# Second projection packed into the first columns, mixing begun at tile 4, and new splits of the layer norms and gate weights

**Trace summary.** One profiled execution on the slowest core, in us unless ns is written; L12 is line 12 of the kernel. 1 busy time (PEld: TensorE's weight loads), 2 busy tenths in 40 slices (PEclk: granted clock), 3 DMA queues, 4 the chain that ended last, 5 costly groups with the idle time before them and its releaser, 6 DMA issues.

```text
span 1074.8 us, 13196 instructions
## 1 busy us (share of the span) xinstructions
PE 1007.3 (94%) x4932; PEld 845.0 (79%) x4932; DVE 559.2 (52%) x1020; ACT 289.0 (27%) x546; POOL 171.8 (16%) x219
## 2 busy tenths in 40 slices
PE   4768999999999998999999999989999997999998
PEld 3657887888887996977777688658777996999886
DVE  4766668678755585875111544652377310124244
ACT  5465223123224242231212321130033310135300
POOL 8010101001002004031120000100520007046100
PEclk9879999999999998999999999989999998999999
DMA  8120312102102013121030455363442102012053
GB/s 311 41 74 5 82 27 87 47 16 74 46 14 92 3 47 102 48 88 70 19 103 13 128 180 178 131 216 115 155 147 94 67 1 79 1 40 59 1 182 143
DMA packets 47037, 89.30 MB, mean 83 GB/s; under 512 B 16484, under 2 KB 19920, under 8 KB 46952
## 3 DMA queue, kind: packets, MB, share of 16 engines
q1 hardware_dynamic: 38472, 59.76, 17.0%
q0 software_dynamic: 8480, 28.45, 8.6%
HBM read 63.94 MB, written 23.76 MB: 82 GB/s over the span
## 4 chain that ended last, share of the span: by engine, by line
PE 77%; DVE 10%; POOL 5%; ACT 4%; issue 3%; DMA 1%; POOLq 0%; DVEq 0%; SPq 0%; ACTq 0%
PE PS L1300 8%; PE PS L1302 8%; PE PS L1301 8%; PE PS L1408 8%; PE PS L1409 8%; PE PS L1410 8%; PE PS L1466 4%; PE PS L1468 4%; POOL ring L401 4%; PE PS L1339 3%; PE PS L1490 3%; PE PS L1489 3%; PE PS L1488 3%; PE PS L1534 2%; PE PS L1536 2%
## 5 line engine op out<-in xcount | busy, mean ns | idle before, releaser
L1300 PE MATMUL PS<-ring,act_t 128*128 128x512 f32 (+1 forms) x480 | 196.9, 410 | 4.4 <-POOL ring L401 4.4
L1302 PE MATMUL PS<-ring,act_t 128*128 128x512 f32 (+1 forms) x480 | 192.0, 400 | 0.0
L1301 PE MATMUL PS<-ring,act_t 128*128 128x512 f32 (+1 forms) x480 | 191.8, 400 | 0.0
L1408 PE MATMUL PS<-act_t,ring 128*128 128x416 f32 (+1 forms) x432 | 162.8, 377 | 14.7 <-POOL ring L401 12.1
L1409 PE MATMUL PS<-act_t,ring 128*128 128x416 f32 (+1 forms) x432 | 154.4, 357 | 0.0
L1410 PE MATMUL PS<-act_t,ring 128*128 128x416 f32 (+1 forms) x432 | 153.9, 356 | 0.0
L1300 PEld LDWEIGHTS PS<-ring,act_t 128*128 128x128 f32 (+1 forms) x480 | 90.9, 189 | 28.7 <-POOL ring L401 7.4
L1302 PEld LDWEIGHTS PS<-ring,act_t 128*128 128x128 f32 (+1 forms) x480 | 90.5, 188 | 22.8
L1301 PEld LDWEIGHTS PS<-ring,act_t 128*128 128x128 f32 (+1 forms) x480 | 90.9, 189 | 21.4 <-issue 0.5
L1408 PEld LDWEIGHTS PS<-act_t,ring 128*128 128x128 f32 x432 | 83.0, 192 | 22.7 <-POOL ring L401 15.3
L1409 PEld LDWEIGHTS PS<-act_t,ring 128*128 128x128 f32 x432 | 83.1, 192 | 4.4 <-issue 3.6
(11 more groups left out here) (185 smaller groups left out, 1719.6 us busy)
## 6 DMA issues: line engine op xcount, KB each, us to landing
stage<-in_wslices_dram POOLq DMA_DIRECT2D x60, 256.0 KB, 3.0
stage_x<-in_wslices_dram POOLq DMA_DIRECT2D x36, 256.0 KB, 3.1
xr<-x_d SPq DMA_DIRECT2D x27, 256.0 KB, 3.2
phin_d<-phiq SPq DMA_DIRECT2D x8, 625.0 KB, 3.2
xrow<-in_x_dram SPq DMA_DIRECT2D x9, 512.0 KB, 3.6
xh<-in_x_dram SPq DMA_DIRECT2D x18, 256.0 KB
x_d<-xh SPq DMA_DIRECT2D x18, 256.0 KB
x_d<-xr SPq DMA_DIRECT2D x18, 256.0 KB, 2.1
```

The costliest lines, as they stand in the source:

```text
L1300: pe.matmul(out_ap, node_rows(0, k, t), ring[:, slot(k0 + k), 0, :], start=(k == 0), stop=False)
L1301: pe.matmul(out_ap, node_rows(1, k, t), ring[:, slot(k0 + k), 0, :], start=False, stop=False)
L1302: ins = pe.matmul(out_ap, node_rows(0, k, t), ring[:, slot(k0 + k), 1, :], start=False, stop=(k == KD - 1))
L1408: pe.matmul(out_ap, w[0], x_t[:, 0, k, o:o + n], start=(k == 0), stop=False)
```

**Timings so far.**

- time, median of 3: 1076.46 us
- profiled execution, its own time: 1076.82 us
- its span: 1074.8 us
- mean granted TensorE clock: 0.972
- TensorE matmul busy: 1007.3 us (94%)
- TensorE weight loads busy: 845.0 us (79%)
- VectorE busy: 559.2 us (52%)
- ScalarE busy: 289.0 us (27%)
- GpSimd busy: 171.8 us (16%)
- chain that ended last: PE 77%, DVE 10%, POOL 5%, ACT 4%, issue 3%

**Task.**

```python
xn = layernorm(x)                                  # 1250 x 1024
h = xn @ W
gnn = relu(segment_sum(h[src] * norm[:, None], dst) + b)     # norm = dinv[src] * dinv[dst]
Q, K, V = (heads(xn @ Wc.T + bc) for c in "qkv")   # 16 heads of 64
phiQ, phiK = elu(Q) + 1, elu(K) + 1
S, Z = phiK.T @ V, phiK.sum(rows)
mix = ((phiQ @ S) / (phiQ @ Z + 1e-6)) @ Wo.T + bo
x = x + gnn + mix
y = layernorm(x)
h = silu(y @ w1.T * s1) * (y @ w2.T * s2)          # 512 wide
h = gelu(h @ h1.T * t1); h = gelu(h @ h2.T * t2)
return x + h @ w3.T * s3
```

**Modification.** It has these parts:

- The second half of h for tiles 0 to 7 goes into columns 0 to 511 of all eight operand rows. The queries are cut anew: sixteen pieces of 369 columns (512 to 1249, all eight rows) are split during the aggregation, sixteen of 256 columns after it, through four buffers.
- Mixing runs in the tile order 4 to 9, then 3 to 0. The first halves of tiles 4 and 5 come right after the aggregation, four operator units of the second half after each of them; then both halves of each tile in turn, with one load, one bias and one store of a full row for each tile. The gate's first slab takes the column chunks in the order 2, 1, 0.
- The first layer norm takes its statistics three tiles ahead instead of two, spread within the step; the edge list is cut into parts for steps 1 to 5; the first product of keys and values waits for half a tile of transposed rows; low halves of slices 3, 5 and 7 are made by VectorE, and GpSimd refills the first buffers after all eight.
- Gate slices 66 to 71 and 74 to 79 are split by ScalarE (high) and VectorE (low) instead of GpSimd, and from slice 72 on ten staging buffers are used instead of four.
- The last product waits for the pieces of its own tile's columns instead of all of them.

```diff
 LO_POOL = 10
 LO_DVE = 40
+SECOND = 72
+BY_HAND = (*range(66, 72), *range(74, 80))
+LO_FIRST = (3, 5, 7)
 WO_BUFS = 4
 PH_BUFS = 3
 XR_BUFS = 3
@@ -74,21 +77,29 @@
 
 
 
-PIECES = [(f + 4 * g, c) for g in range(2) for c in range(3) for f in range(4)]
-EARLY_PIECES = 12
+MIX_ORDER = [4, 5, 6, 7, 8, 9, 3, 2, 1, 0]
+EARLY = [(f, o, 369) for o in (512, 881) for f in range(KD)]
+LATE = [(f, o, 256) for o in (256, 0) for f in range(KD)]
+PIECES = EARLY + LATE
+LATE_BUFS = 4
 
 
 def pieces_of(t):
 
-    return range(2 * t, 2 * t + 2) if 2 * t < EARLY_PIECES else range(0)
+    return range(2 * t, 2 * t + 2) if t < len(EARLY) // 2 else range(0)
 
 
 def pieces_before(t):
 
-    return EARLY_PIECES + 4 * (1 + sum(t * P + rows(t) > CHUNKS[c][0] for c in (1, 2)))
-
-
-GATED = [(2 * s + f, c) for s in range(2) for c in range(3) for f in range(2)]
+    return len(EARLY) + (0 if t >= 4 else KD if t >= 2 else 2 * KD)
+
+
+def tile_of(i):
+    return i if i < NT else MIX_ORDER[i - NT]
+
+
+GATED = [(f, c) for c in (2, 1, 0) for f in range(2)] + [(2 + f, c) for c in range(3) for f in range(2)]
+
 
 
...
-    u += [("m", 1, p) for p in range(KD)]
-    u += [("mix", 0, t) for t in range(NT)]
-    u += [("mix", 1, t) for t in range(NT)]
+    for g in range(2):
+        u += [("mix", 0, MIX_ORDER[g])] + [("m", 1, 4 * g + p) for p in range(4)]
+    u += [("mix", 1, t) for t in MIX_ORDER[:2]]
...
             if t < NT - 2:
-                return act_t[0:rows(t), hl, 4:8, t * P:t * P + P]
+                k, o = 4 * (t % 2), t // 2 * P
+                return act_t[0:rows(t), hl, k:k + 4, o:o + P]
             return ring[0:rows(t), 4 + t - (NT - 2), hl, :].rearrange("p (a b) -> p a b", a=4)
+
+        def piece_in(i):
+
+            n = PIECES[i][2]
+            if i < len(EARLY):
+                return ph_in[:, i % PH_BUFS, 0:n]
+            j = (i - len(EARLY)) % LATE_BUFS
+            return ph_in[:].rearrange("p a b -> p (a b)")[:, n * j:n * j + n]
 
         def as_rows(ap, half):
...
 
         def stage_slot(n):
-            return n % STAGE_A if n < HI_ACT else n % STAGE_B
+            if HI_ACT <= n < SECOND:
+                return n % STAGE_B
+            return n % STAGE_A if n < HI_ACT else (n - SECOND) % STAGE_A
...
-            return uses[i:i + 1]
+            return [m for m in uses[i:i + 1] if not n < SECOND <= m or stage_slot(m) < STAGE_B]
 
...
+            def xr_load(j):
+                t, b = MIX_ORDER[j], j % XR_BUFS
+                if j >= XR_BUFS:
+                    sp.wait_ge(x2_stored[b], 16 * (j // XR_BUFS))
+                    sp.wait_ge(xn_ready, NT + j - XR_BUFS + 1)
+                sp.dma_start(xr[0:rows(t), b, :], xrows(x1_d, t)).then_inc(xr_in[b], 16)
...
+                if n >= KD:
+                    reload(n)
+
+            def reload(n):
                 for m in loads_freed_by(n):
                     pool.wait_ge(w_ready, n + 1)
                     load(m)
 
-            for n in range(8):
+            for n in range(KD):
                 weights(n)
             link(nc.gpsimd.memset(eps_sb, DEN_EPS))
             nc.gpsimd.memset(ones[:], 1.0).then_inc(consts, 1)
@@ -601,6 +631,8 @@
                            allow_small_or_imprecise_dtypes=True).then_inc(consts, 1)
             nc.gpsimd.iota(thr[:], [[WIN, NWIN]], base=0, channel_multiplier=0,
                            allow_small_or_imprecise_dtypes=True).then_inc(consts, 1)
...
+            wait_full(pool, UNIT["m", 1, KD - 1])
+            for n in range(HI_ACT, HI_ACT + 2):
+                weights(n)
+            for n in range(SECOND + STAGE_B, SECOND + STAGE_A):
+                load(n)
+            for n in range(HI_ACT + 2, len(slices)):
...
+                if step < 7:
+                    ln_root(step + 3)
...
             wait_full(act, UNIT["agg", 1, NT - 1])
+            for i in range(4):
+                ph_split(len(EARLY) + i)
             for p in range(KD):
-                if p < 4:
-                    ph_split(EARLY_PIECES + p)
                 m_out(1, p)
-            for i in range(EARLY_PIECES + 4, 3 * KD):
-                ph_split(i)
-            for t in range(NT):
-                ln_root(NT + t)
-                if t >= 1:
-                    transposed_hi(NT + t - 1)
-                ln_apply(NT + t)
+            for j in range(NT):
+                if j == NT - 1:
+                    act.wait_ge(w_ready, BY_HAND[0])
+                    for n in BY_HAND[0:6]:
+                        hi(n)
+                ln_root(NT + j)
+                if j >= 1:
+                    transposed_hi(NT + j - 1)
+                ln_apply(NT + j)
...
+                    act.wait_ge(w_ready, BY_HAND[6])
+                    for k in BY_HAND[6:]:
+                        hi(k)
                 wait_read(act, UNIT["b", f, c])
...
             ln_stats(1)
             transposed_lo(0)
+            weight_lo(dve, LO_FIRST[0])
             ln_finish(1)
-            edge_list_at = 2
+            for n in LO_FIRST[1:]:
+                weight_lo(dve, n)
+            dve.wait_ge(x_in[0], 32)
+            ln_stats(2)
+            edge_parts = {1: edge_keys, 2: edge_constants, 3: edge_ranges, 4: edge_scores, 5: edge_most, 8: edge_bounds}
...
-                if step < 8:
-                    dve.wait_ge(x_in[step % 2], 16 * ((step + 2) // 2 + 1))
-                    ln_stats(step + 2)
-                    ln_finish(step + 2)
                 if step < 9:
                     transposed_lo(step + 1)
-                if step == edge_list_at:
-                    edge_list()
-                if step == 8:
-                    edge_bounds()
+                if step == 0:
+                    ln_finish(2)
...
                 link(dve.tensor_tensor(kb[0:r, b, :], PS[0:r, bank(u), 0:256], kvb[0:r, s % 2, 0:256], ALU.add))
                 dve.tensor_scalar(kmin[0:r, b, :], kb[0:r, b, :], 0.0, None, ALU.min).then_inc(kmin_ready, 1)
+                if step < 7:
...
+                if step < 7:
+                    dve.wait_ge(ksum_ready, step + 1)
+                    ln_finish(step + 3)
...
+            def mix_bias(j):
+
+                r, b = rows(MIX_ORDER[j]), j % XR_BUFS
+                dve.wait_ge(bo_in, 16)
+                dve.wait_ge(xr_in[b], 16 * (j // XR_BUFS + 1))
+                link(dve.tensor_tensor(xr[0:r, b, :], xr[0:r, b, :], bo_sb[0:r, :], ALU.add))
+
+            def mix_out(half, j):
+                t = MIX_ORDER[j]
                 r = rows(t)
                 u = UNIT["mix", half, t]
                 wait_full(dve, u)
-                a = xr[0:r, i % XR_BUFS, 512 * half:512 * half + 512]
+                dve.wait_ge(xr_in[j % XR_BUFS], 16 * (j // XR_BUFS + 1))
+                a = xr[0:r, j % XR_BUFS, 512 * half:512 * half + 512]
                 dve.tensor_tensor(a, PS[0:r, bank(u), :], a, ALU.add).then_inc(acc_free[bank(u)], 1)
-                wait_read(dve, u)
-
-            for i in range(EARLY_PIECES + 4, EARLY_PIECES + 8):
...
-                ln_finish(NT + t)
-                if t + 1 < NT:
-                    mix_bias(NT + t + 1)
+
+            for i in range(4):
+                ph_rest(len(EARLY) + i)
+            for j in range(2):
+                mix_out(0, j)
+                wait_read(dve, UNIT["mix", 0, MIX_ORDER[j]])
+                mix_bias(j)
+                for p in range(4 * j, 4 * j + 4):
+                    m_lo(1, p)
+            for j in range(NT):
+                if j >= 2:
+                    mix_out(0, j)
+                if j == NT - 1:
+                    for n in BY_HAND[0:6]:
+                        weight_lo(dve, n)
+                mix_out(1, j)
+                for half in range(2):
+                    wait_read(dve, UNIT["mix", half, MIX_ORDER[j]])
+                ln_stats(NT + j)
+                if 1 <= j < NT - 1:
+                    transposed_lo(NT + j - 1)
...
                 ua, ub = UNIT["a", f, c], UNIT["b", f, c]
+                if i == 5:
+                    for k in BY_HAND[6:]:
+                        weight_lo(dve, k)
                 wait_read(dve, ua)
                 wait_full(dve, ub)
...
+            def gemm_rows(u, t, k0, first, last, fresh=False):
 
                 b = open_unit(u)
                 out_ap = PS[0:rows(t), b, :]
                 for k in range(KD):
+                    if fresh and k % 4 == 0:
+                        pe.wait_ge(tr_lo, 2 * t + 1 + k // 4)
+                    if fresh and t == 0 and k == 4:
+                        transpose_tile(1)
                     if first:
                         pe.wait_ge(w_ready, slice_ready(k0 + k))
                     pe.matmul(out_ap, node_rows(0, k, t), ring[:, slot(k0 + k), 0, :], start=(k == 0), stop=False)
...
                     pe.wait_ge(bounds_ready, 1)
                     pe_more = pe.value_load(more_i[0:1, 0:1], min_val=0, max_val=NCH + 1)
-                if s == 0:
-                    pe.wait_ge(tr_lo, 2 * (t + 1))
```

(165 more changed lines are left out.)

54 lines of the change are left out of this document (32 added, 22 removed).

**Forecast.** TensorE was taken to bound the kernel nearly everywhere, with gains only where it idles or has a low clock. Savings of 11 + 3 + 6 + 5 + 9 = 34 us gave 1042 us, 8 in 10 between 1031 and 1055.

**Outcome.** Run time went down by 4.0%.

The kernel after takes 1033.57 us (median of 4 runs, 1031.62 to 1034.41), against 1076.82 before in the same comparison. The ratio is 0.9596, with a 95% interval of 0.9579 to 0.9613: 43.2 us faster. The forecast was 1042 us.

The account below looks back on a forecast made before the run.

Parts of the forecast that it names:

- The opening, sized at 11 us from 24 us on: Layer norms and first projections, 24 to 100 us: about 65 of 76 us left, 11 saved of TensorE's 17.5 idle.
- The start, sized at 3 us: Before 24 us, low halves of the first slices: three made on VectorE and later reloads save about 3 us.
- Aggregation to mixing, 6 us: 20 us there: packed columns let tiles 4 and 5 mix at once, operators between; 5 idle plus 3 clock, less 2.
- Waits of the second norm and in front of the last product, 3.3 and 1.9 us: Mixing to gate: waits for normalized rows (3.3 us) and in front of the last product (1.9) go, 5 us saved.
- Gate weights, 9 us: 19 us in the gate: splitting on ScalarE and VectorE with ten buffers removes 7.0 of waits, about 2 of slow clock.
- The way in which it might have ended slower: First gate slab split in series before the gate, VectorE delaying operators and norms at every tile: about 1080 us; chance 0.02.
- The sum of 34: Total us saved over the whole kernel: 11 + 3 + 6 + 5 + 9, which gives 1042 us.

**Why the prediction was right, and where it was short.**

The main cause of the 43 us is the opening. With the opening alone put back the kernel took 1053.07 us for 1033.57, so 19.5 of the 43.2 us come from there. Within it the cause is the layer norm taken ahead: the order in which VectorE works, not how much it does. Norms put back alone cost 20.6 us (1054.17), the edge list put back in one piece alone 5.3 us (1038.84). From the old opening, norms ahead bring 14.2 us (1053.07 to 1038.84, together with the wait for half a tile and the small changes of the first 25 us), spreading the edge list on top 5.3, and all of these without the norms nothing. The wait for half a tile and the low halves on VectorE were not put back by themselves.

**The opening, sized at 11 us from 24 us on: the step that failed, low by 7.** The forecast left 65 of 76 us, gave VectorE's 53.61 busy us in them as the reason, and took back only idle time of TensorE, 11 of 17.5 us. From the third tile's transposes to the tenth's it took 71.2 us before and 53.1 after, 18.1 less. TensorE's idle time there fell from 17.3 to 1.8 us, and its busy time by 2.7, at a clock of 0.95 for 0.88, a term that the forecast did not have for this stage. VectorE's work did not bind: its busy time was 49.75 us before and 44.72 after, of 53.1, so it was not full even then. Its gaps were waits in round trips with ScalarE: it stood 12.6 us, in seven waits, for the high halves of transposed tiles, and after the change not at all. In the kernel with the norms back in line these waits were 12.5 us again, and the series from statistics to transposed low halves lasted 6.4 us at every tile.

The Trainium skill, page Perfetto Trace Analysis, section Optimizing Scalar/DVE Operations, says that where these engines are not saturated but cause bubbles elsewhere, breaking up instructions may let work complete sooner. Here no instruction was made smaller, but a block of them was spread over five steps, and in this sense the case agrees: 5.3 us, though only once the norms were ahead.

**The start, sized at 3 us by low halves moved to VectorE and later reloads: it failed too, high by 2.** The third tile's transposes came 1.1 us earlier (23.89 for 25.02). The first product started earlier, at 12.21 us for 16.8, but VectorE now makes low halves of weights between the parts of the norms, and TensorE waited 3.34 us for the third tile's norm, with slow transposes behind (1.97 us for 1.04). The two misses leave the opening at 19.3 for a forecast of 14.

**Aggregation to mixing, 6 us: right.** Measured 6.2. Of the two reasons given, that no piece of phi stands in the way of tiles 4 and 5 and that operators run between their products, the second is shown: with the operators back to back and all else kept, the stage took 16.7 us instead of 9.5, which is no less than the 15.75 before. But 6.8 of the 16.7 are one wait for operand loads that this order of the queue issues late, where such waits came to 2.9 us in the kernel before. So interleaving is worth between about 3 and 7 us, by estimate, and what packing adds to it stays open. That packing is what allows a tile to mix so early follows from the code; that was not run by itself.

**Waits of the second norm and in front of the last product, 3.3 and 1.9 us: right in kind.** Both waits are gone. Mixing up to the gate is 4.9 us shorter; TensorE is busy 107.96 of 108 us there. The remaining 1.6 of the 4.9 are shorter busy time at the same clock of 1.00; their cause stays open. A new wait of 1.6 us for the last tile's normalized rows arose in the gate.

**Gate weights, 9 us: right, in part by luck.** With the wait in front of the last product the stage was forecast to gain 10.9 us and gained 11.1, by two misses that cancel: TensorE's busy time fell by 3.8 us, from 168.9 to 165.1, where 2 were forecast, and the new wait took 1.6. With the second slab alone back on GpSimd the kernel took 1042.86 us, 9.3 more. In its profiled run, with 10.6 us more in this stage, 6.4 of them were idle time and 4.2 slower matmuls: 20 us around the change of slabs had a clock of 0.77, where the kernel after has 1.00. It is GpSimd's pace that counts, 2.82 us a slice with ten staging buffers, as with four. The GPSIMD Engine Reference of the Trainium skill, section Engine selection, puts GpSimd at about twice VectorE's time for two-input elementwise work; here the same subtraction took 1.29 us there and 0.70 on VectorE, 1.8 times.

**The way in which it might have ended slower**, the first gate slab split late and in series and VectorE late at every tile, came about only at the last tile: the new wait of 1.6 us in the gate is for a norm that starts behind the split of that slab on ScalarE and VectorE. From 697 to 805 us TensorE lost nothing. With the first slab alone back on GpSimd, freed at 793 us for a gate at 804, that wait was gone and one of 1.1 us for GpSimd in its place, and the kernel took 1031.86 us (ratio 0.9591 for 0.9596). So the split of that slab by ScalarE and VectorE brought nothing.

The sum of 34 was low by 9 us, or by 8 in the profiled spans: 5.3 in the opening, 1.6 in mixing and 1.6 in the last product, which was put at nothing. There, before, the first 12.3 us, right behind the wait of 1.9 us that the change removed, ran at a clock of 0.86; after, at 1.00. The other parts were within 1 us.

**What to carry to other kernels.**

Where two engines hand a tile back and forth in front of TensorE, the busy share of neither says what the stage will take (VectorE was busy 49.75 of 71.2 us and still held TensorE): follow the chain across one tile, and move the part that depends on no recent result (here the statistics of a later tile) into the time in which the engine waits. Here cutting up a long block of side work paid only then. Independent products placed between short units that wait for loads or evictions hid those waits, and the slow engine that prepared gate weights was not helped by ten buffers for four; taking the second slab away did help, by 9.3 us; taking the first away did not.

**What was not expected of the hardware.**

A hole in TensorE's work can cost more than its length. In the opening, behind single waits of 3.34 us (after) and 5.73 us (before), the next eight transposes took 1.97 and 1.94 us for 1.04, at a granted clock of 0.50 both times. Not every wait does this: with the norms back in line, waits of 2.81 and 2.88 us were followed by transposes of 1.06 us at a clock of 1.00. What separates the two is not shown. The wait for the second slab, 7.0 us, came with matmuls of 0.55 us for 0.35 and a granted clock of 0.86 even in the 12 us after it. Of the 42.3 us of span that the change saved, about 13 are shorter busy time of the same 4932 matmuls, not idle time removed. The 12 us behind the wait for the second slab, before:

```profile
905.00:917.00 12.00, 12.00 (x57) 11.72 (x57) 1.25 (x2) 1.17 (x2) 3.61 (x5) 0.86 0.18 56
```

GpSimd's 2.8 us a slice is for 1.9 us of busy work on it; its load issue of 0.55 us and the 0.30 us in front of it stand in the same series, here with the first slab back on GpSimd:

```profile
793.39 0.61 POOL L418 CAST ring<-stage 128x512 fp32r<-128x512 f32 x1 [55.91 <-PE PS L1561]
794.09 1.28 POOL L425 TENSOR_TENSOR ring<-stage,ring 128x512 fp32r<-128x512 f32 x1
795.67 0.55 POOL L600 DMA_DIRECT2D stage<-in_wslices_dram  x1 [0.30 <-POOL ring L425]
796.22 0.62 POOL L418 CAST ring<-stage 128x512 fp32r<-128x512 f32 x1
```
